# Layer norm, turning and copies moved inside the blocks of the causal, local and window attention stages, with the rotary table built on GpSimd and the causal weight loads reordered

**Trace summary.** How to read it: one execution, slowest core, us unless ns; L and a number is a source line. 1 busy time by engine, 2 the same in 40 slices (tenths; PEclk the granted TensorE clock), 3 DMA queues, 4 the chain that set the end, 5 groups by cost and what they waited for, 6 DMA issues and landing times. The chain is left out here.

```text
span 4422.8 us, 163253 instructions
## 1 busy us (share of the span) xinstructions
PE 4047.5 (92%) x70368; PEld 2719.7 (61%) x70368; DVE 3022.9 (68%) x4958; ACT 2664.0 (60%) x4712; POOL 2177.5 (49%) x1276
## 2 busy tenths in 40 slices
PE   7999599999999999999559999999999999977949
PEld 4555366666666666666336666666666666666736
DVE  5666577777777777777357777777777777654444
ACT  4555366676666666676236766666666766633423
POOL 0000176666666666665037666666666666421303
PEclk9999799999999999999669999999999999997959
DMA  1000144433443343443024433433444434200000
GB/s 44 20 20 17 56 106 108 112 104 104 109 112 102 104 111 102 110 107 86 7 63 112 111 100 106 111 102 105 109 102 109 107 101 116 64 6 3 1 3 11
DMA packets 234224, 352.16 MB, mean 80 GB/s; under 512 B 35776, under 2 KB 116272, under 8 KB 227376
## 3 DMA queue, kind: packets, MB, share of 16 engines
q1 hardware_dynamic: 233520, 341.82, 29.1%
HBM read 139.30 MB, written 1.05 MB: 32 GB/s over the span
## 5 line engine op out<-in xcount | busy, mean ns | idle before, releaser
L399 POOL TENSOR_TENSOR ffn_qk<-ffn_cos_part,ffn_sin_part 128x1024 f32<-128x1024 f32 x384 | 904.2, 2355 | 346.3 <-DVE ffn_sin_part L450 346.3
L405 POOL TENSOR_TENSOR ffn_qk<-ffn_qk,ffn_norms 128x1024 f32<-128x1024 f32 x384 | 730.6, 1903 | 316.8 <-ACT ffn_norms L560 308.9
L445 DVE TENSOR_TENSOR ffn_cos_part<-ffn_ps_f,all_table 128x1024 f32<-128x1024 f32 x384 | 470.0, 1224 | 532.0 <-ACT ffn_squares L549 532.0
L637 PE MATMUL ffn_ps_f<-ffn_w_qk,ffn_R 128*128 128x512 f32 x1536 | 752.8, 613 | 22.7 <-POOL ffn_places L392 11.4
L412 POOL TENSOR_TENSOR ffn_probs<-ffn_probs,ffn_inv_sum 128x1024 f32<-128x1024 f32 x192 | 365.3, 1903 | 458.0 <-DVE ffn_inv_sum L487 458.0
L549 ACT ACTIVATE ffn_squares<-ffn_ps_f 128x512 f32<-128x512 f32 x768 | 451.4, 598 | 104.1 <-PE ffn_ps_f L637 103.5
L450 DVE TENSOR_TENSOR ffn_sin_part<-ffn_ps_f,all_table 128x512 f32<-128x512 f32 x768 | 490.4, 680 | 0.0
L685 PEld LDWEIGHTS ffn_ps_t<-ffn_probsT,ffn_values 64*64 64x64 f32 x24576 | 376.5, 135 | 146.1 <-issue 104.9
L457 DVE TENSOR_REDUCE ffn_sum_sq<-ffn_squares 128x16 f32<-128x1024 f32 x384 | 463.6, 1207 | 0.0
L647 PEld LDWEIGHTS ffn_ps_t<-all_ident,ffn_qk 128*128 128x128 f32 x3072 | 350.6, 141 | 145.4 <-issue 142.2
L647 PE MATMUL ffn_ps_t<-all_ident,ffn_qk 128*128 128x128 f32 x3072 | 399.7, 273 | 29.3 <-ACT ffn_oT L574 24.5
(11 more groups left out here) (358 smaller groups left out, 6724.2 us busy)
## 6 DMA issues: line engine op xcount, KB each, us to landing
ffn_values<-ffn_v_rows SPq DMA_DIRECT2D x1248, 128.0 KB, 2.4
ffn_w_qk<-in_Wqkv SPq DMA_DIRECT2D x48, 1024.0 KB, 5.4
ffn_values<-ffn_v_rows SPq DMA_DIRECT2D x576, 64.0 KB, 2.0
ffn_w_v<-in_Wqkv SPq DMA_DIRECT2D x48, 512.0 KB, 6.0
ffn_w_o<-in_Wo SPq DMA_DIRECT2D x48, 512.0 KB, 4.8
ffn_w<-in_W SPq DMA_DIRECT2D x48, 341.0 KB
attn_a_w_pair<-in_a_qkv SPq DMA_DIRECT2D x32, 192.0 KB, 2.4
ffn_w<-in_W SPq DMA_DIRECT2D x48, 128.0 KB
```

Of the source, the lines that this page charges most:

```text
L399: pool.tensor_tensor(qk[:, g, :], cos_part[:, :], sin_part[:, :], ALU.add).then_inc(summed, 1)
L405: pool.tensor_tensor(view, view, norms[:, g, :].unsqueeze(2).to_broadcast([P, HEADS, DH]), ALU.mult).then_inc(qk_ready, 1)
L445: dve.tensor_tensor(cos_part[:, :].rearrange("p (h e) -> p h e", e=DH), ps_f[:, :].rearrange("p (h e) -> p h e", e=DH), cos, ALU.mult)
L637: pe.matmul(ps_f[:, 512 * (c % 2):512 * (c % 2) + 512], R[:, s % B, P * k:P * k + P], w_qk[:, s % 2, 512 * c:512 * c + 512], start=True, s ...
```

**Timings so far.**

| what | value |
|---|---|
| time, median of 3 runs | 4433.54 us (4429.82 to 4437.67) |
| the profiled execution's own time | 4424.48 us |
| its span | 4422.8 us |
| mean granted TensorE clock (share of full) | 0.958 |
| busy: PE, PEld | 4047.5 us (92%), 2719.7 us (61%) |
| busy: DVE, ACT, POOL | 3022.9 us (68%), 2664.0 us (60%), 2177.5 us (49%) |
| HBM traffic | 32 GB/s over the span |

**Task.**

```python
def _layernorm(x, axis=-1, eps=1e-05):
    m = jnp.mean(x, axis=axis, keepdims=True)
    v = jnp.var(x, axis=axis, keepdims=True)
    return (x - m) / jnp.sqrt(v + eps)
...
# attn_a of layer 0: causal attention, 16 heads of 64
att = jnp.einsum('bhcq,bhCq->bhcC', q, k) / d_query
att = jnp.where(causal, att, -jnp.inf)
p = jax.nn.softmax(att, axis=-1)
y = jnp.einsum('bhcC,bhCv->bhcv', p, v)
z = jnp.einsum('dvh,bhcv->bcd', W, y) * (math.sqrt(d_embed / d_value) / num_heads)
...
# ffn (run twice): 6 layers of local attention with a window of 32, 16 heads of 64, and a feed-forward
q = l2norm(q) * qs
k = l2norm(k) * ksc
q = q * cos * scale + rotate_half(q) * sin * scale
k = k * cos * inv + rotate_half(k) * sin * inv
...
# attn_a of layer 1: windowed attention over a neighbourhood of 3 x 64
```

**Modification.**

`Normed`, which the experts stages used already, computes the norm of one sequence after the other, and turns and copies a sequence while the next is measured. The causal, local and window stages now call it inside their own blocks. The blocks for norm, turning and rotary table ahead of them are gone; the channel and time attention keep theirs. Copies of the turned sequences go to ScalarE. In the causal stage the copy of a sequence's tokens (`tokens`) is left out, and the matmuls read YT directly; GpSimd multiplies the rotary table there; and SyncE waits and loads in another order.

```diff
@@ class Normed: moved up; new argument copied; one increment a sequence
         def copy(b):
             act.wait_ge(self.turned, b + 1)
             for dst, rows in self.outs(b):
-                act.activation(dst, self.banks[b][rows, :], ACT.Copy).then_inc(self.copied, 1)
+                last = act.activation(dst, self.banks[b][rows, :], ACT.Copy)
+            last.then_inc(self.copied, 1)
...
         factors(0)
         factors(1)
         for b in range(2, B):
             factors(b)
             copy(b - 2)
         copy(B - 2)
         copy(B - 1)
@@ ffn_stack
+        normed = Normed(nc, new, X, Y, ident, [ps_s[:, 0:512], ps_s[:, 512:1024], ps_m[0][:, :], ps_m[1][:, :]],
+                        lambda b: [(R[0:DH, b, 0:S], slice(0, DH)), (R[DH:P, b, 1:S + 1], slice(DH, P))], x_ready)
...
-            for b in range(B):
-                wait(dve, entered, b + 1)
-                bank = (ps_s[:, 0:512], ps_s[:, 512:1024], ps_m[0][:, :], ps_m[1][:, :])[b]
-                dve.tensor_copy(R[0:DH, b, 0:S], bank[0:DH, :])
-                dve.tensor_copy(R[DH:P, b, 1:S + 1], bank[DH:P, :]).then_inc(x_ready, 1)
...
+            normed.vector(dve)
             dve.wait_ge(const_ready, CONSTS)
...
             act.preload_act_table_set("natural_log_exp_and_others")
+            normed.scalar(act)
...
+            normed.tensor(pe)
             pe.wait_ge(const_ready, CONSTS)
             run(step)
@@ causal_attention
-        transpose_stream(nc, tag + "_turn", Y, YT, ident)
...
             load(0, 0)
             load(1, 1)
-            load_out(0, 0)
-            load_out(1, 1)
-            with sp.Fori(1, STEPS // 2) as two_steps:
-                i = 2 * two_steps
-                sp.wait_ge(v_full, i - 1)
-                load(i, 0)
-                sp.wait_ge(v_full, i)
-                load(i + 1, 1)
-                sp.wait_ge(z_full, i - 1)
-                load_out(i, 0)
-                sp.wait_ge(z_full, i)
-                load_out(i + 1, 1)
+            sp.dma_start(base[:, :, :, :], dram["rotary"]).then_inc(rot_loaded, 16)
+            sp.dma_start(scales[:, :, :, :].rearrange("p l a e -> p (l a e)"),
+                         dram["qk_scales"].partition_broadcast(P)).then_inc(rot_loaded, 16)
+            for j in range(STEPS):
+                if j + 2 < STEPS:
+                    sp.wait_ge(v_full, j + 1)
+                    load(j + 2, j % 2)
+                wait(sp, z_full, j - 1)
+                load_out(j, j % 2)
...
+            pool.wait_ge(rot_loaded, 32)
+            for l in range(DEPTH):
+                for j in range(TPB):
+                    pool.tensor_tensor(table[:, l, j, :, :], base[:, j, :, :], scales[:, l, :, :],
+                                       ALU.mult).then_inc(built, 1)
...
-                if s.front:
-                    copy_tokens(i, p)
...
+            normed.vector(dve)
             run(step)
...
+            normed.scalar(act)
             run(step)
...
-                        wait(pe, tok_ready, i + 1)
+                        wait(pe, v_ready, i)
                         wait(pe, x_added, i - 2)
-                        pe.matmul(ps_x[:, :], w_pair[:, p, 0, :], tokens[:, p, :, :], start=True,
+                        pe.matmul(ps_x[:, :], w_pair[:, p, 0, :], tokens, start=True,
                                   stop=True).then_inc(q_full, 1)
...
+            normed.tensor(pe)
             pe.wait_ge(made, 2)
+            pe.wait_ge(normed.copied, B)
             run(step)
@@ window_attention
+        normed = Normed(nc, new, X, Y, ident, [ps_s[:, b, :] for b in range(B)],
+                        lambda b: [(padded[:, b, HALF_WIN:HALF_WIN + S], slice(0, P))])
...
@@ build
-            if not stage.startswith("moe"):
+            if stage in ("attn_b", "attn_t"):
                 layernorm(nc, stage + "_norm", X, Y)
...
-                if stage == "ffn0":
-                    rotary_tables(nc, stage, table, dram)
```

More of the change, by code:

```diff
@@ L90, in _, with __init__, vector, measure @@
             act.activation(rstd[:, :], rstd[:, :], ACT.Exp, scale=-0.5).then_inc(rstd_ready, 1)
+class Normed:
+    def __init__(self, nc, new, X, Y, ident, banks, outs, copied=None):
+        self.X, self.Y, self.ident, self.banks, self.outs = X, Y, ident, banks, outs
+        self.stats = new.sb("n_stats", [P, NT, 6])
+        self.mean_var = new.sb("n_mean_var", [P, NT, 2])
+        self.log_var = new.sb("n_log_var", [P, NT])
+        self.rstd = new.sb("n_rstd", [P, NT])
+        (self.measured, self.moments, self.eps_added, self.logged, self.rstd_ready, self.centred, self.turned,
+         own) = (new.sem(n) for n in ("n_measured", "n_moments", "n_eps_added", "n_logged", "n_rstd_ready",
+                                      "n_centred", "n_turned", "n_copied"))
+        self.copied = own if copied is None else copied
+    def vector(self, dve):
+        def measure(b):
+            for t in range(TPB * b, TPB * b + TPB):
+                dve.bn_stats(self.stats[:, t, :], self.X[:, slot(t), :]).then_inc(self.measured, 1)
+            for t in range(TPB * b, TPB * b + TPB):
+                dve.wait_ge(self.measured, t + 1)
+                dve.bn_aggr(self.mean_var[:, t, :], self.stats[:, t, :]).then_inc(self.moments, 1)
+            dve.wait_ge(self.moments, TPB * b + TPB)
+            tiles = slice(TPB * b, TPB * b + TPB)
+            dve.tensor_scalar(self.log_var[:, tiles], self.mean_var[:, tiles, 1], LN_EPS, None,
+                              ALU.add).then_inc(self.eps_added, 1)
+        def centre(b):
+            dve.wait_ge(self.rstd_ready, b + 1)
+            for t in range(TPB * b, TPB * b + TPB):
+                dve.tensor_scalar(self.Y[:, slot(t), :], self.X[:, slot(t), :], self.mean_var[:, t, 0:1],
+                                  self.rstd[:, t:t + 1], ALU.subtract, ALU.mult).then_inc(self.centred, 1)
+        measure(0)
+        for b in range(1, B):
+            measure(b)
+            centre(b - 1)
+        centre(B - 1)
+    def scalar(self, act):
+        def factors(b):
+            tiles = slice(TPB * b, TPB * b + TPB)
+            act.wait_ge(self.eps_added, b + 1)
+            act.activation(self.log_var[:, tiles], self.log_var[:, tiles], ACT.Ln).then_inc(self.logged, 1)
+            act.wait_ge(self.logged, b + 1)
+            act.activation(self.rstd[:, tiles], self.log_var[:, tiles], ACT.Exp, scale=-0.5).then_inc(self.rstd_ready, 1)
+        def copy(b):
+            act.wait_ge(self.turned, b + 1)
+            for dst, rows in self.outs(b):
+                last = act.activation(dst, self.banks[b][rows, :], ACT.Copy)
+            last.then_inc(self.copied, 1)
+        factors(0)
+        factors(1)
+        for b in range(2, B):
+            factors(b)
+            copy(b - 2)
+        copy(B - 2)
+        copy(B - 1)
+    def tensor(self, pe):
+        for b in range(B):
+            pe.wait_ge(self.centred, TPB * b + TPB)
+            for j in range(TPB):
+                last = pe.transpose(self.banks[b][:, P * j:P * j + P], self.Y[:, slot(TPB * b + j), :], self.ident[:, :])
+            last.then_inc(self.turned, 1)
@@ L118, in rotary_base @@
     return np.ascontiguousarray(tab.reshape(TPB, P, 4, DH).transpose(1, 0, 2, 3)).astype(np.float32)
[L121 to L142, removed]
 def ffn_stack(nc, tag, X, Y, table, ident, identb, dram):
@@ L203, in ffn_stack @@
                                  "const_ready"))
-        (entered, x_ready, proj_full, squared, rotated, summed, sumsq_ready, clamped, logged,
+        (x_ready, proj_full, squared, rotated, summed, sumsq_ready, clamped, logged,
          rn_ready, qk_ready, qT_full, kT_full, qT_ready, kT_ready, v_full, v_ready) = (new.sem(n) for n in (
-             "entered", "x_ready", "proj_full", "squared", "rotated", "summed", "sumsq_ready",
+             "x_ready", "proj_full", "squared", "rotated", "summed", "sumsq_ready",
              "clamped", "logged", "rn_ready", "qk_ready", "qT_full", "kT_full", "qT_ready", "kT_ready", "v_full",
@@ L898, in causal_attention @@
-def causal_attention(nc, tag, X, Y, ident, identb, dram):
+def causal_attention(nc, tag, X, Y, table, ident, identb, dram):
     STEPS = B * PAIRS
@@ L907, in causal_attention @@
         YT = new.sb("YT", [P, NT, P])
-        transpose_stream(nc, tag + "_turn", Y, YT, ident)
+        base = new.sb("base", [P, TPB, 4, DH])
+        scales = new.sb("scales", [P, DEPTH, 4, DH])
         w_pair = new.sb("w_pair", [P, 2, 3, P])
@@ L911, in causal_attention @@
         causal = new.sb("causal", [P, P], BF16)
-        tokens = new.sb("tokens", [P, 2, TPB, P])
         qT = new.sb("qT", [P, 2, S])
@@ L925, in causal_attention @@
         ps_o = new.ps("ps_o", [P, 512])
[L926 to L929, removed]
+        normed = Normed(nc, new, X, Y, ident, [bank[:, :] for pair in ps_s for bank in pair],
+                        lambda b: [(YT[:, TPB * b:TPB * b + TPB, :].rearrange("p j t -> p (j t)"), slice(0, P))])
```

(38 more changed lines are left out.)

**After the run.** Run time went down by 1.7%.

The changed kernel took 4358.73 us (median of 4 runs, 4351.55 to 4360.47), the kernel before beside it 4435.34 us: a ratio of 0.9826, 95% interval 0.9809 to 0.9843, 76.6 us faster. The profiled execution after took 4358.97 us with a span of 4357.2 us at a mean granted clock of 0.96; its span is 65.6 us under that of before.

A forecast was written before the change was run, and what follows sets the result against it. The prediction took TensorE to set the causal stage's pace, waiting for late pair weights, with nothing overlapping at stage starts; gains of 24 + 24 + 9.5 + 2 + 2 = 61.5 us gave 4372 us, range 4358 to 4388.

The forecast's parts named there:

- the sum of 61.5 us: Whole kernel: gains of 24 + 24 + 9.5 + 2 + 2 us, giving 4372 us.
- 24 us of TensorE's 27.1 us of waits for them: Causal stage: issuing each load once its half is free takes back some 24 us of pair-weight waits.
- leaving out the token copy gives nothing: Causal stage: leaving out the copy shortens VectorE's queue alone; nothing counted for it.
- The 24 us ahead of the first local stack: Ahead of ffn0: 34.6 us of norm, table, turning and masks shrink to 10.5 to 11 us, gaining 24.
- the 9.5 us ahead of the second: Ahead of ffn1: the norm's 10.7 us overlap with masks of about the same length, gaining 9.5 us.
- the rotary table would cost GpSimd's idle time and nothing else: Causal stage: making the rotary table there costs GpSimd idle time; no loss counted in the sum.
- the 2 us forecast: Causal start, first projection at 29.14 us: ScalarE's table swaps pace the norm, so 2 of a possible 7 us gained.
- The 2 us forecast for the window stage: Window stage start: the norm is overlapped but stays on the chain, so only 2 us gained.
- The opposite outcome: Causal start and steps: added GpSimd and ScalarE work costs 32 x 2 = 64 us, giving 4440 us; chance of slower 0.01.

The follow-up runs named there:

- the second comparison: The changed kernel run once more, unaltered, against the kernel before, on the chip that also ran the new load order alone: 4361.00 us against 4427.25 us, ratio 0.9847.

**Why the forecast held, and where its terms were off.**

The forecast was 4372 us, 61.5 us faster; the kernel took 4358.73 us, 0.7 us above the lower end of the forecast range of 4358 to 4388, and 4361.00 us in the second comparison, 66 us faster. The main cause is twofold. Some 26 to 28 us come from the order of the causal weight loads, which SyncE used to issue only behind a wait for an output projection, although their half of the buffer had long been free: the new order alone, in the kernel before, made it 26 us faster (4401.29 against 4427.25 us), and the stretch between first and last causal query projection went from 428.1 to 400.4 us. Some 34 us come from the starts of the two local stacks, where norm, turning and masks (and ahead of the first the rotary table) ran one behind the other: from the start of the norm to the first projection the first went from 34.6 to 10.3 us and the second from 19.9 to 10.4 us. These lengths hardly vary: in the two traces with the old starts 34.5 and 34.6 us in the first stack, 19.9 and 20.0 us in the second; in the six with the new ones 10.2 to 10.5 and 10.3 to 10.7 us. All that was changed beside the order gave 40 us together (4401.29 to 4361.00 us on one chip); no run put the old starts of the local stacks back alone.

That the sum of 61.5 us came so near is in part luck, since errors cancel. In the two traces, 65.6 us apart, the stretch that the order shortens gave 4.6 us more than forecast, the causal start and the window stage 5.6 us less, and 4.8 us lie in the rest of the span, which the forecast does not count.

- The forecast that SyncE's waits hold the pair weights back, and that 24 us of TensorE's 27.1 us of waits for them come back, was right for the waits: TensorE was idle 23.8 us less between the first and the last projection (the other 3.5 us are the wait for the very first weights, ahead of the stretch). It was short for the stretch, which lost 28.6 us. It left out that TensorE comes back from some of the waits at a lower clock: in the kernel before it was busy 402.4 us in the stretch, with the new order alone 398.4 us, for the same matmuls. With the old order put back into the changed kernel the stretch took 431.5 us, of which 24.8 us were waits and 7 us slower matmuls. The Trainium skill, "TensorE: Matmul & The Clock Gate", section "HAM oscillation — how this bites in real kernels", tells of waits for DMA that lower the matmul clock. These traces agree (0.98 to 0.99 granted over a stretch with 14 waits, 1.00 without them), but only for some of the waits: in the page's example every wait does it, here two of 14 in the kernel before and four of 14 with the old order put back.
- That leaving out the token copy gives nothing was right. With the copy put back VectorE was busy 10 us more and the stretch was 1.6 us longer, all of it in the first two steps.
- The 24 us ahead of the first local stack (24.3) and the 9.5 us ahead of the second (9.5) were right, and so was the reason: norm and turning on one side and GpSimd's masks on the other take about the same time, and GpSimd's last mask operation starts 0.3 us ahead of the first projection in the first stack and 0.9 us ahead in the second.
- One step failed: that the rotary table would cost GpSimd's idle time and nothing else. While GpSimd multiplied it, the centring of a sequence (four operations of VectorE, the last part of the norm) took 2.63 and 2.53 us where it takes 1.11 us without it. With the table back in its own block the first causal projection came at 26.6 in place of 28.2 us. So the first projection came, in these traces, 1.0 us earlier than in the kernel before (29.14 us) and not the 2 us forecast; without the table's work it comes 2.5 us earlier. It is a small loss: that kernel, with the table's 14 us back ahead of the first local stack, gained 54 us in place of 66.
- The 2 us forecast for the window stage were half right at best. Its first projection came 13.6 us after the start of the stage before and 12.6 us after: 1.0 us gained. Behind it the two traces show 3.6 us lost, up to the first row maximum, at a granted clock of 1.00 before and 0.50 after. At 0.50 the old form took 23.1 us to its first row maximum in two other kernels and the new form 21.8 us: 1.3 us gained. The lower clock hid it; whether the new form brings that clock more often is not shown (all five traces with the new form had it, two of three with the old).
- The opposite outcome, in which GpSimd's and ScalarE's added work slows every causal step by 2 us, did not come: the steps' mean went from 13.8 to 12.9 us (428.1 and 399.5 us over 31).

The gap between the 76.6 and the 66 us of the two comparisons is not settled by a cause in the change: both kernels were the same in both, the intervals overlap (70 to 85 us and 61 to 75 us), the traces say 65.6 us, and stretches of unchanged code differ by some us between executions. From its first projection on the first local stack took 1610.6 to 1614.4 us in eight traces, and the window stage in its old form 186.2, 188.1 and 192.9 us in three. So the 4.8 us in the rest of the span need no cause either.

**What to carry to other kernels.**

A single queue that waits in program order holds back every later load: write its waits in the order in which the buffers come free, and read in the trace when a load is issued, not only when it lands. Beside the waits of TensorE count also the slower matmuls that can follow them. At a stage's start, put setup that waits on nothing beside the norm; but before calling the time of an idle engine free, look in the trace whether its work makes another engine's operations longer.

**What the runs showed of the hardware.**

- GpSimd's elementwise multiplication can slow VectorE's operations from SBUF to SBUF: four `tensor_scalar` of 128x128 float32 took 1.11 us alone and 2.4 to 2.95 us beside it (in two traces of the changed kernel), while copies from PSUM in the same 16 us took 0.69 us as ever. Beside GpSimd's mask operations at the start of the local stacks the same four took 1.11 to 1.15 us, so not all work of GpSimd does it. The Trainium skill, "GPSIMD Engine Reference", section "1. Specifications", says that the two engines share SBUF interfaces and names the kinds of VectorE instruction that collide. The runs agree that the two engines can collide and give the size for this pair of operations; which of these kinds it is here, they do not show.
- ScalarE swapped tables between every logarithm and exponential of the causal start, eight loads of 1.28 us (first at 10.98, last at 22.21 us), and none in the norm of the local stacks, where a set is loaded by name first (one load of 1.28 us at 457.20). The Trainium skill, "ScalarE: Activation LUTs", section "Table sets: the hidden batching unit", says that one set holds both functions and that one load is enough. Here one load was enough where the kernel had named the set, and it was not in the causal start, where no set is named; no run names it there.
- A wait of about 2 us can leave TensorE at the lower of its two levels (1.2 GHz: four score matmuls took 1.23 us in place of 0.70), but not every wait does. In the kernel before two of the 14 steps that began behind a wait took 14.6 us and the others 13.1 us, which steps without a wait took too; with the old order put back into the changed kernel four of 14 were long (14.6 to 14.7 us). Of the six waits of 2.0 to 2.3 us in these two traces five stood ahead of a long step, of the 22 shorter ones (1.4 to 1.8 us) one did. Slower matmuls cost 4.0 and 7.2 us in all in the two traces.
